# Graph network kernel: 52 instead of 84 table products ahead of the gathers, block 1 ranked behind block 0's sort, and scaled one-hots of two blocks shared by VectorE

## The diff under test

Three things. 52 products instead of 84 run ahead of the loop, and the slots of the front begin at product 42 instead of 56; the other 32 are computed in pieces in the loop, at the same pace. Block 1's ranking starts at slot 130 instead of slot 0, denser, and 44 slots without a tile to sort (`PAUSE`) lie between the sorts of blocks 0 and 1; block 2's ranking starts at slot 200; the front of the loop takes three slots per item instead of two. VectorE scales the one-hots of every second group of four tiles in block 0 and of every fourth in block 1, 96 tiles in all. Besides, 36 of block 0's counts are issued ahead of the flag on the edge order, the packing of blocks 2 to 12 moves behind block 1's `finish`, and `scatter` copies two windows behind the scan.

```diff
 AHEAD = BT + 16
-FIRST, BEHIND, TABLED = 4 * EARLY + 36, 2, 4 * EARLY + 64
+FIRST, BEHIND, TABLED = 4 * EARLY + 22, 2, 4 * EARLY + 32
+PAUSE, PACKED = 44, 2 * BT
 TABLE_PACE = 6
...
         def lead(i):
-            return min(AHEAD + 2 * i, PRE + i)
+            return min(AHEAD + 3 * i, PRE + PAUSE + i)
+        def slot_of(s):
+            if s < BT:
+                return s
+            return s - PAUSE if s >= BT + PAUSE else None
...
             if b == 0:
-                return TABLED // 4 - 2
+                return TABLED // 4 - 3
             first = b * BT - (W - 1)
...
                 e.wait_ge(s_xtc, w)
-            if 4 * w > TABLED + 4:
+            if 4 * w > TABLED:
                 e.wait_ge(s_xe, 4 * (w - 1) + 1)
...
-        def edges_float(e):
+        def edges_float(e, count_first):
             last = slice((RAW_G - 1) * P, RAW_G * P)
...
             c(e.tensor_copy(win_b, raw_i["src"]))
+            count_first()
             e.wait_ge(s_badsum, 1)
...
             e.wait_ge(s_cols, len(packs))
-            c(e.tensor_copy(int_c, c_c))
-            c(e.tensor_scalar(int_c, int_c, P - 1, None, ALU.bitwise_and))
-            c(e.tensor_scalar(c_c, int_c, float(1 + HALF // 2), None, ALU.add))
-            c(e.scalar_tensor_tensor(int_c, pos_c, float(P), c_c, ALU.mult, ALU.add))
-            c(e.tensor_scalar(high_c.bitcast(I32), int_c, HALF.bit_length() - 1, None, ALU.arith_shift_right))
-            c(e.tensor_scalar(int_c, int_c, HALF - 1, None, ALU.bitwise_and))
-            c(e.tensor_copy(high_c, high_c.bitcast(I32)))
-            c(e.tensor_scalar(low_c, int_c, -float(HALF // 2), None, ALU.add))
+            pack_columns(e, c, 0, PACKED)
+        def pack_columns(e, c, lo, hi):
+            ints, codes, rows_, lows, highs = (v[:, lo:hi] for v in (int_c, c_c, pos_c, low_c, high_c))
+            c(e.tensor_copy(ints, codes))
+            c(e.tensor_scalar(ints, ints, P - 1, None, ALU.bitwise_and))
+            c(e.tensor_scalar(codes, ints, float(1 + HALF // 2), None, ALU.add))
+            c(e.scalar_tensor_tensor(ints, rows_, float(P), codes, ALU.mult, ALU.add))
+            c(e.tensor_scalar(highs.bitcast(I32), ints, HALF.bit_length() - 1, None, ALU.arith_shift_right))
+            c(e.tensor_scalar(ints, ints, HALF - 1, None, ALU.bitwise_and))
+            c(e.tensor_copy(highs, highs.bitcast(I32)))
+            c(e.tensor_scalar(lows, ints, -float(HALF // 2), None, ALU.add))
...
-        def sealing(t, lag):
-
-            b, r = divmod(t - lag, BT)
+        def sealing(s, lag):
+            u = slot_of(s - lag)
+            if u is None:
+                return None
+            b, r = divmod(u, BT)
             if r == BT - 1 and 0 <= b < BLOCKS - 1:
                 return b
-            return BLOCKS - 1 if t - lag == T - 1 else None
+            return BLOCKS - 1 if u == T - 1 else None
+        RANK_FIRST, RANK_SECOND = BT + 2, BT + 72
         def rank_slot(b):
-            return 0 if b == 1 else (b - 1) * BT - 4
-
-        RANK_ROWS, RANK_OVER = 112, 126
-        assert RANK_ROWS + 3 <= 117
-
-        def ranking(t):
+            return {1: RANK_FIRST, 2: RANK_SECOND}.get(b, (b - 1) * BT - 4 + PAUSE)
+        def rank_rows(b):
+            return 84 if b == 2 else 112
+        def rank_over(b):
+            return 70 if b == 1 else rank_rows(b) + 14
+        assert all(rank_slot(b) + rank_over(b) <= rank_slot(b + 1) + 5 for b in range(1, BLOCKS - 1))
+        assert all(rank_slot(b) + rank_rows(b) + 7 < b * BT + PAUSE for b in range(2, BLOCKS))
+        assert RANK_FIRST + 41 < BT + PAUSE
+        def ranking(s):
             for b in range(1, BLOCKS):
-                s = t - rank_slot(b)
-                if 0 <= s < RANK_OVER:
-                    yield b, s
-
-        SLOTS0 = PRE + ITEMS
+                n = s - rank_slot(b)
+                if 0 <= n < rank_over(b):
+                    yield b, n
         s_close, s_closeput, s_closehot = (sem(n) for n in ("s_close", "s_closeput", "s_closehot"))
         PERM, LISTED = 1, 2
-        CLOSE_AT = T + 22
-        WALK_AT = CLOSE_AT + 14 - PRE
+        CLOSE_AT = T + PAUSE + 22
+        WALK_AT = CLOSE_AT + 14 - PRE - PAUSE
         LAG, PACE = 3, 2
...
+        def scalar_weighs(t):
+            j = t // FOUR
+            return j % 2 == 0 if t < BT else j % 4 != 3 if t < 2 * BT else True
+        def weighed_at(e, t):
+            if not scalar_weighs(t):
+                built.done(e, t // FOUR)
+            else:
+                weighed.done(e, sum(scalar_weighs(u) for u in range(t)))
         def l0_scalar(e):
             def weigh(t):
+                if not scalar_weighs(t):
+                    return
                 built.done(e, t // FOUR)
...
-            def slot(t):
-                if t < T:
+            def slot(s):
+                t = slot_of(s)
+                if t is not None and t < T:
                     sort(t)
-                b = sealing(t, 4)
+                b = sealing(s, 4)
                 if b is not None:
                     place(b)
-                b = sealing(t, 18)
+                b = sealing(s, 18)
                 if b is not None:
                     carry_on(b)
-                if t == CLOSE_AT + 2:
+                if s == CLOSE_AT + 2:
                     close_place()
-                for b, s in ranking(t):
-                    if b == 1 and s == 13:
+                for b, n in ranking(s):
+                    if b == 1 and n == 13:
                         counts(b)
-                    if s == (23 if b == 1 else 1):
+                    if n == (16 if b == 1 else 1):
                         windows(b)
-                    if s == (49 if b == 1 else 115):
+                    if n == (34 if b == 1 else rank_rows(b) + 3):
                         turn_pos(b)
-                    if s == (111 if b == 1 else 121) and b + 1 < BLOCKS:
+                    if n == (68 if b == 1 else rank_rows(b) + 9) and b + 1 < BLOCKS:
                         counts(b + 1)
...
                     slot(t)
-                if n == 4 * EARLY + 7:
+                if n == 4 * EARLY + 3:
                     counts(0)
-                if n == 4 * EARLY + 12:
+                if n == 4 * EARLY + 8:
                     windows(0)
-                if n == 4 * EARLY + 33:
+                if n == 4 * EARLY + 21:
                     turn_pos(0)
...
                 n = tiles_of(b)
-                if j < W:
-                    run[j] = c.add(e.tensor_tensor_scan(cum_p[0:n, j % RANK_RING, :], ones_p[0:n, 0:P], seen[0:n, j, :],
-                                                        offs[0:n, j:j + 1], ALU.mult, ALU.add))
-                if j >= 1:
-                    w = j - 1
+                if j >= BACK:
+                    w = j - BACK
                     c.upto(max(run[w], taken.get(w - 1, 0)))
...
                                                                       cum_p[0:n, w % RANK_RING, :]))
-                if j == W:
+                if j < W:
+                    run[j] = c.add(e.tensor_tensor_scan(cum_p[0:n, j % RANK_RING, :], ones_p[0:n, 0:P], seen[0:n, j, :],
+                                                        offs[0:n, j:j + 1], ALU.mult, ALU.add))
+                if j == W - 1 + BACK:
                     c.upto(c.n)
...
-            def rank_part(t):
-                for b, s in ranking(t):
+            def rank_part(s):
+                for b, n in ranking(s):
                     if b == 1:
-                        for w in range(4 * s, min(4 * s + 4, W)):
+                        for w in range(4 * n, min(4 * n + 4, W)):
                             count(1, w)
-                        if s == 22:
+                        if n == 15:
                             offsets(1)
-                        for j in range(max(2 * (s - 23), 0), min(2 * (s - 22), W + 1)):
+                        for j in range(max(3 * (n - 16), 0), min(3 * (n - 15), W + BACK)):
                             scatter(1, j)
-                        if s == 58:
+                        if n == 40:
                             finish(1)
-                        if 60 <= s < 60 + W:
-                            count(2, s - 60)
+                        if n == 41:
+                            pack_columns(e, c, PACKED, T)
+                        for w in range(max(2 * (n - 42), 0), min(2 * (n - 41), W)):
+                            count(2, w)
                     else:
-                        if s == 0:
+                        if n == 0:
                             offsets(b)
-                        for j in range(max((s - 2) * (W + 1) // RANK_ROWS, 0), min((s - 1) * (W + 1) // RANK_ROWS, W + 1)):
+                        m = rank_rows(b)
+                        for j in range(max((n - 2) * (W + BACK) // m, 0), min((n - 1) * (W + BACK) // m, W + BACK)):
                             scatter(b, j)
-                            if j >= 2 and b + 1 < BLOCKS:
```

(60 more changed lines are left out.)

## The computation

```python
xt = einsum('ni,rio->rno', x, weight)          # 8 relations: the table
messages = xt[edge_type, dst]                  # one table row per edge
out = segment_sum(messages, src, 6250)         # dst is sorted, src is not
x = layernorm(x + relu(out + bias))
x = layernorm(x + attention_block(x, edge_weight, src, dst))   # layer 1
```

## Where the time went without the edit

| | before |
|---|---|
| median of 3 runs | 5063.55 us |
| the profiled execution: its time, its span | 5072.35 us, 5070.6 us |
| granted TensorE clock, mean | 0.956 |
| busy: PE, DVE, ACT, POOL | 4222.5, 4384.0, 2808.5, 3207.9 us |
| gathers of layer 0 (L875) | 1617, busy 1573.8 us |

### One profiled run, no edit

How to read it: one execution, slowest core, us unless ns; L and a number is a source line. 1 busy time by engine, 2 the same in 40 slices (tenths; PEclk the granted TensorE clock), 3 DMA queues, 4 the chain that set the end, 5 groups by cost and what they waited for, 6 DMA issues and landing times. The chain is left out here.

```text
span 5070.6 us, 85961 instructions
## 1 busy us (share of the span) xinstructions
PE 4222.5 (83%) x20459; PEld 3122.8 (62%) x20459; DVE 4384.0 (86%) x11710; ACT 2808.5 (55%) x7582; POOL 3207.9 (63%) x3329
## 2 busy tenths in 40 slices
PE   8877777777777667657999999999899999998998
PEld 3455655665444444434677777777777777776666
DVE  5898888889989887666599999999999999998665
ACT  4875555555445444001577777777777777773222
POOL 2066777777777777777377777777777777770000
PEclk9999999999989898778999999999999999999999
DMA  6234444443333333435767777777777777773000
GB/s 200 77 106 133 136 136 136 140 131 114 104 104 104 102 104 104 132 106 175 225 202 215 215 216 216 216 216 215 216 216 215 216 215 215 215 216 94 7 14 29
DMA packets 312381, 778.97 MB, mean 154 GB/s; under 512 B 75107, under 2 KB 131681, under 8 KB 311889
## 3 DMA queue, kind: packets, MB, share of 16 engines
q0 software_dynamic: 212592, 654.04, 44.2%
q1 hardware_dynamic: 95665, 116.48, 7.3%
q10 hardware_dynamic: 3632, 2.88, 0.2%
HBM read 691.52 MB, written 81.59 MB: 152 GB/s over the span
## 5 line engine op out<-in xcount | busy, mean ns | idle before, releaser
L875 POOL DMA_INDIRECT big<-xt_table,big x1617 | 1573.8, 973 | 744.5 <-issue 457.5
L1886 POOL DMA_INDIRECT big<-kv_table,walk_s x1664 | 1579.0, 949 | 532.8 <-issue 475.6
L1083 PE MATMUL pb<-big,walk_s 128*128 128x256 f32 x3234 | 1095.7, 435 | 308.6 <-DMA big<-xt_table,big 233.3
L910 ACT ACTIVATE walk_s<-walk_s,big 128x128 f16<-128x128 f16 x3136 | 983.5, 401 | 460.5 <-DVE walk_s L1233 460.3
L1312 DVE TENSOR_TENSOR node_a<-node_a,pb 128x256 f32 (+1 forms) x1617 | 674.3, 417 | 322.8 <-PE pb L1083 302.9
L1925 PE MATMUL pb<-big,early 128*128 128x264 f32 x3328 | 834.9, 394 | 98.6 <-issue 82.8
L1083 PEld LDWEIGHTS pb<-big,walk_s 128*128 128x128 f32 x3234 | 569.8, 214 | 429.9 <-DMA big<-xt_table,big 298.4
L1909 PE MATMUL pb<-node_a,late 128*128 x3328 | 810.1, 386 | 1.3 <-issue 0.7
L1925 PEld LDWEIGHTS pb<-big,early 128*128 128x128 f32 x3328 | 597.4, 190 | 218.4 <-issue 116.2
L993 PE MATMUL pb<-walk_s 128*128 128x256 f16 x1568 | 456.4, 294 | 288.6 <-ACT walk_s L910 266.7
L1909 PEld LDWEIGHTS pb<-node_a,late 128*128 128x128 f32 x3328 | 600.5, 190 | 66.3 <-issue 1.8
(11 more groups left out here) (314 smaller groups left out, 5589.2 us busy)
## 6 DMA issues: line engine op xcount, KB each, us to landing
xt_table<-big SPq DMA_DIRECT2D x98, 512.0 KB, 3.0
big<-kv_table,walk_s POOLq DMA_INDIRECT x1664
big<-xt_table,big POOLq DMA_INDIRECT x1617
late<-pen_table SPq DMA_DIRECT2D x832, 12.1 KB
kv_table<-big SPq DMA_DIRECT2D x49, 256.0 KB, 4.3
x_store<-big SPq DMA_DIRECT2D x49, 128.0 KB, 3.8
big<-x_store SPq DMA_DIRECT2D x6, 1024.0 KB, 11.9
out<-big SPq DMA_DIRECT2D x48, 128.0 KB
```

Of the source, the lines that this page charges most:

```text
L875: e.indirect_dma_start(sum_rows[:, q % SUM_ROWS, k, :], None, rows_of, bass.IndirectOffsetOnAxis(ap=idx_all[:, i:i + 1], axis=0))\
L910: ins = e.activation(hot_v[:, t % SORT_HOTS, v, :], hot_q[:, t // FOUR % FOURS, :, t % FOUR], ACT.Copy, scale=part_c[:, t:t + 1])
L1083: e.matmul(pb[:, bank, 0:D], one_hot, sum_rows[:, q % SUM_ROWS, k, :], start=True, stop=True)\
L1886: e.indirect_dma_start(rows[:, q % ROW_RING, k, 0:2 * D], None, kv_table, bass.IndirectOffsetOnAxis(ap=src_i[:, i:i + 1], axis=0))\
```

## Expected

Up to about 2300 us, GpSimd's gathers (2030 us) were taken as the limit, as far as VectorE lets the summing follow. With 50 of 62 us of lead kept, it predicted 5014 us, range 4992 to 5048.

## On the chip

New time over old: 1.0055, so slower.

The changed kernel takes 5097.31 us (median of 8 runs, 5091.99 to 5101.91); run beside it, the kernel before takes 5070.82 us. The ratio is 1.0055, with a 95% interval from 1.0044 to 1.0066: 26 us slower. The prediction was 5014 us.

A forecast was written before the change was run, and what follows sets the result against it.

The forecast's parts named there:

- The first gather comes near 185 us: Front, block 0's sort: estimated at 75 us where it took 116, so the first gather comes 60 to 65 us earlier.
- The scalings cost VectorE 38 us: VectorE: 192 scalings at 0.2 us, 13 us in the loop; with ranking (45) and packing (6), 64 us on the first items.
- VectorE's 140 us of idle time from 300 to 1900 us work most of that off: Loop: VectorE's idle time absorbs most of the 64 us before sorting ends, so 50 of 62 us are kept.
- its way to the other side: VectorE stays behind until sorting ends, its idle time being waits for sums; 38 + 6 us eat the lead: near 5075 us.
- Block 1's ranking leaves the sort and makes it shorter: Block 0's sort: block 1's ranking no longer shares VectorE with it, part of the estimated 75 us instead of 116.
- The 32 products lengthen only a stretch in which TensorE has room: Loop: the 32 products moved there only lengthen a stretch where TensorE has room; no time was charged for them.
- Sharing the scalings takes a load off the engine that paces: Block 0's sort: ScalarE paces it, 86 of 100 us busy; half its scalings and 18 of 28 copies leave it.

## Afterwards

### Why the prediction was wrong

The main cause: the change reorders the front so that VectorE and ScalarE work less at the same time, and this costs about 45 us. With all scaling left on ScalarE, so that beside the 52 early products only the new order (with its empty slots, three slots an item and small moves) was in it, the kernel took 5102.9 us; with the 52 products alone, in the old order, it took 5055.8 us. Relative to the kernel before these are 1.0058 and 0.9968, and the difference of 0.0090 of 5071 us is 46 us. VectorE's work until item 80 is nearly the same in both (314.1 and 310.2 us), its idle time 99 and 64 us; from 60 us to item 80 both engines were busy at once for 173 us in the new order and 205 us in the old, counted from the instructions of the two traces. The sum of the change is then: the 52 products -16 us, the new order +46 us, the sharing of the scalings nothing measurable on top of it (1.0055 with it, 1.0058 without), in all about 26 to 30 us; measured are 26.

- **The first gather comes near 185 us, 60 to 65 us earlier.** Nearly right: it came at 182 us, its wait fell from 185.2 to 118.0 us, by 67 us. But the first sum followed it by 24 us instead of 9, since VectorE, busy for 22 of these 24 us, was ranking block 1 ahead of the first add, so 52 us of the lead were left at item 1.
- **The scalings cost VectorE 38 us, and some 64 us of work come into the loop.** Right in size: the 192 scalings were busy for 39.8 us, and items 1 to 80 took 203 us instead of 140, 63 us more.
- **VectorE's 140 us of idle time from 300 to 1900 us work most of that off; 50 of 62 us are kept.** This is the step that failed: none was kept. The changed kernel was 52 us ahead at item 1, 11 us behind at item 80 and 12 us behind at item 650, and nothing came back. The idle time itself was 166 us and not 140 in the kernel before, but it was no slack: from 500 to 1100 us VectorE idled 73 us before and 78 us after, and 62 and 69 us of it were waits for TensorE's sums. The forecast had named this as its way to the other side and gave slower a chance of 0.05; its 5075 us does not come out of the terms named, since 62 us of lead less 38 + 6 us would still be a gain of 18 us, and it lacked the 15 us of the moved products.
- **Block 1's ranking leaves the sort and makes it shorter.** It does, and that was no gain. With all scaling on ScalarE the first gather came at 195 us with the ranking behind the sort and at 234 us with it inside, yet item 80 came at 413 and 415 us. With the ranking gone and no scaling on VectorE, VectorE was busy 27 of 70 us during the sort and ScalarE all 70; afterwards, from 180 to 260 us, VectorE was busy 75 of 80 us and ScalarE 23. With the scaling shared, as in the changed kernel, ScalarE idled 24 us in one piece at 184 us. The forecast priced what the sort lost, not that the same work would then run alone.
- **The 32 products lengthen only a stretch in which TensorE has room.** Wrong by 15 us, which the forecast put at nothing: items 650 to 900 took 333 us, 319 us with 84 products ahead in the changed kernel, 318 us in the kernel before. TensorE was 78% busy there and not full. That the pieces delay the sums by standing ahead of them in its queue is argued and not shown. Still the trade paid by itself: 52 products alone won 24 us by item 80 and 16 us in all.
- **Sharing the scalings takes a load off the engine that paces.** Only where there is a hole: in the old order it cost 24 us (5080.1 against 5055.8 us), with 37 us more work on VectorE and 13 us less idle time. In block 1, where VectorE paces the loop, giving the scalings back to ScalarE won 10 us (5086.9 against 5097.3 us).

What part of the new order costs what was tried in steps, each on ScalarE's scaling and 52 products. The 44 empty slots with three slots an item, the ranking at its old place and spacing, took 5084.0 us, 28 us above the old order. By item 80 VectorE had 23 us more idle time, 15 us of them in two waits while block 0's list was made and the empty slots left nothing beside it. That kernel also has the counts ahead of the flag, the late packing, the copies two windows behind and block 2's ranking later, which were not tried singly. With the dense spacing of block 1's ranking it took 5094.4 us, 10 us more, and item 80 came 14 us later; started behind the sort as well, 5102.9 us, 8 us more, with item 80 unchanged. The intervals of neighbours overlap (1.0020 to 1.0045, 1.0031 to 1.0064, 1.0041 to 1.0076), so neither of these two steps is told from nothing by the times alone; that the first costs something rests on item 80. So no single move is to blame; an expectation that putting the ranking back would return 30 us or more fell, since VectorE's hole only moved (VectorE 38 of 80 us busy from 180 to 260 us).

A page of the Trainium skill bears on this: "Perfetto Trace Analysis", section "Optimization Strategy", says that where the most-contended engine changes over time, interleaving the regimes may help. The traces agree: the old order interleaves VectorE's ranking with ScalarE's scaling, the change takes them apart, and with 52 products ahead and all scaling on ScalarE VectorE's idle time until item 80 is 64 us interleaved and 99 us apart. The section "Optimizing Scalar/DVE Operations" of the same page says that it may make sense to move work from a saturated VectorE to ScalarE. The runs agree: the change did the opposite in block 1, where VectorE was 97% busy from 200 to 300 us, and undoing it won 10 us.

### What to carry to other kernels

Choose a mark that every version passes with the same work done, and write the time there as busy plus idle time of the engine that limits: an earlier start is only worth the idle time that it removes, less the work that it adds. Idle time of an engine that is 80 to 90% busy in a steady loop is not slack to be counted on; look at what it waits for there. Before moving work out of a stretch that another engine paces, ask whether it was free there.

### What the runs showed of the hardware

TensorE's granted clock was lower in the front where it had less to do: from 180 to 260 us it was 0.56 in the changed kernel with ScalarE scaling all (41 of 80 us busy) and 0.81 with the 52 products alone (62 of 80 us busy), so at the lower of its two levels of 1.2 and 2.4 GHz for a part of the time. No time is put down to it; in the former VectorE was 94% busy (75.36 of 80 us) in this stretch.

VectorE scales a one-hot of 128 columns faster than ScalarE does. In VectorE's timeline of the changed kernel eight scalings start at 116.99 us and the next operation at 118.57 us, 0.20 us each, though the mean of one as recorded is 283 ns:

```profile
116.99 1.66 DVE L1288 TENSOR_SCALAR walk_s<-walk_s,big 128x128 f16<-128x128 f16 x8 [1.29 <-PE pb L1031]
118.57 1.83 DVE L1276 TENSOR_TENSOR walk_s<-walk_s,big 128x512 f16<-128x512 f16 x4
```

With ScalarE scaling all and busy for the whole of 70 us, it finished 230 operations, 0.30 us each. The mean of one as recorded (397 ns in the changed kernel) overstates its cost in a row, since the next one starts before the recorded end of the last.
